# A software pipeline of a gated attention loop, re-staged from two units deep to four

### What is the reference?

```python
q, k = rope(x @ Wq.T), rope(x @ Wk.T)            # B=4, T=256, D=256; 16 heads of 128
s   = clip(x @ Ws1.T @ Ws2.T + bs2, -32, 32)     # 64 slots per head, Ws1 has rank 16
z   = cumlogsumexp(s, axis=time); es = exp(s); enz = exp(-z)
A   = tril(q @ k.T * DK ** -0.5)
ok  = enz * (A @ es)                             # scores of the slots
qv  = softmax(ok)
W2  = tril((qv * enz) @ es.T)                    # weights of the tokens
o   = W2 @ v                                     # v = x @ Wv.T, g = x @ Wg.T
x   = layernorm(x + (rms(o) * g_norm * silu(g)) @ Wo.T)
```

### What was edited?

TensorE's order in a step becomes: scores of unit u, token weights of u-1, slot scores of u, outputs of u-1, turned scores of u (all fp32); then slots of u+1, q and k of u+2, output projection of u-2, values and gates of u+1 (all fp32r); then the turned outputs of u-1 and turned probabilities of u. Token weights move to the banks 0 and 1, which q and k hold; slots move to bank 3. The rotated q and k and the inverse sums get two buffers. In the prologue q and k of unit 1 are projected ahead of the loop, the loads of the constants and of x are cut in parts and reordered, VectorE instead of GpSimd makes the low part of the first value weights, and s1 is split straight from PSUM, with no raw copy. The orders of the other engines follow.

```diff
@@ buffers, banks @@
-        rot = sb("rot", [P, 8 * 2 * T])
-        swq, swk, qcos, kcos, qsin, ksin, qr, kr = (rot[:, n * 2 * T:(n + 1) * 2 * T] for n in range(8))
+        rot = sb("rot", [P, 10 * 2 * T])
+        swq, swk, qcos, kcos, qsin, ksin, qr0, qr1, kr0, kr1 = (rot[:, n * 2 * T:(n + 1) * 2 * T] for n in range(10))
+        qr, kr = (qr0, qr1), (kr0, kr1)
-        enzT = sb("enzT", [P, T])
+        enzT = sb("enzT", [P, 2, T])
-        ps_q, ps_k, ps_s = ps[:, 0, :], ps[:, 1, :], ps[:, 0, :]
+        ps_q, ps_k, ps_s = ps[:, 0, :], ps[:, 1, :], ps[:, 3, :]
-        ps_aw = ps[:, 4:6, 0:384]
+        ps_a = ps[:, 4:6, 0:384]
-        S1_CHUNKS = ((6, slice(0, T)), (6, slice(T, 2 * T)), (7, slice(2 * T, 4 * T)))
+        S1_CHUNKS = ((6, slice(0, T)), (7, slice(T, 2 * T)), (1, slice(2 * T, 4 * T)))
+        def weight_banks(u):
+            return (4, 5) if u == LAST else (0, 1)
@@ loads @@
+                sp.dma_start(con[:, C_COS:C_TRI], consts[:, C_COS:C_TRI]).then_inc(ld_cos, 16)
+                sp.dma_start(xraw[:, :, T:2 * T], x_feat[:, :, T:2 * T]).then_inc(ld_x1, 16)
                 sp.dma_start(raw_tiles[:, :, W_VG], by_tile[:, :, W_VG]).then_inc(ld_wv0, 16)
                 sp.dma_start(wraw[:, W_S:W_END], w_pairs[0][:, W_S:W_END]).then_inc(ld_wv0, 16)
-                sp.dma_start(mrow[:, :, :], mask.broadcast_to([P, B, S2 // 4])).then_inc(ld_mask, 16)
-                sp.dma_start(con[:, :], consts).then_inc(ld_con, 16)
-                sp.dma_start(xraw[:, :, T:B * T], x_feat[:, :, T:B * T]).then_inc(ld_xr, 16)
+                sp.dma_start(con[:, C_TRI:C_END], consts[:, C_TRI:C_END]).then_inc(ld_con, 16)
+                sp.dma_start(xraw[:, :, 2 * T:B * T], x_feat[:, :, 2 * T:B * T]).then_inc(ld_xr, 16)
...
+                sp.dma_start(mrow[:, :, :], mask.broadcast_to([P, B, S2 // 4])).then_inc(ld_mask, 16)
@@ TensorE: waits @@
                 def project_q(n):
-                    after(pe, ve_sc, n)
+                    if n > 2:
+                        pe.wait_ge(ve_wt, 2 * (n - 3) + 1)
...
                 def turn_probs(u):
                     pe.wait_ge(ac_exp, u + 1)
+                    if u < LAST:
+                        pe.wait_ge(ve_cum, u + 2)
                 def token_weights(u):
                     pe.wait_ge(ve_qet, u + 1)
+                    if u + 2 < UNITS:
+                        pe.wait_ge(ve_qcos, u + 3)
+                        pe.wait_ge(ac_swq, u + 3)
+                        pe.wait_ge(ve_kcos, u + 3)
+                        pe.wait_ge(ac_swk, u + 3)
@@ TensorE: prologue @@
                 slot_inner(0)
-                pe.wait_ge(ld_con, 16)
-                for tt in range(TT):
-                    project_vg(0, tt)
-                pe.wait_ge(s1_ok, 2)
-                slots(0)
-                scores(0)
...
-                slot_inner(1)
-                slot_inner(2)
+                pe.wait_ge(x_ok, 2)
+                project_q(1)
+                project_k(1)
+                slots(0)
+                project_vg(0, 0)
+                project_vg(0, 1)
                 pe.wait_ge(ld_con, 16)
@@ TensorE: step(u) @@
-                    if u > 0:
-                        scores(u)
-                    project_q(u + 1)
-                    slot_scores(u)
-                    project_k(u + 1)
-                    turn_scores(u)
-                    slots(u + 1)
-                    if u > 0:
-                        turn_outputs(u - 1)
-                    project_vg(u + 1, 0)
-                    turn_probs(u)
-                    project_vg(u + 1, 1)
-                    if u == LAST - 1:
-                        turn_x1(0)
-                    token_weights(u)
-                    if u > 0:
-                        project_out(u - 1)
-                    outputs(u)
+                    scores(u)
+                    if u == 0:
+                        slot_inner(1)
+                    else:
+                        token_weights(u - 1)
                     slot_scores(u)
+                    if u == 0:
...
+                        slot_inner(2)
+                    else:
+                        outputs(u - 1)
                     turn_scores(u)
+                    if u == LAST - 1:
+                        project_out(u - 2)
                     slots(u + 1)
+                    if u + 2 < UNITS:
+                        project_q(u + 2)
+                        project_k(u + 2)
+                        if u > 1:
+                            project_out(u - 2)
+                    project_vg(u + 1, 0)
+                    project_vg(u + 1, 1)
                     if u > 0:
                         turn_outputs(u - 1)
                     turn_probs(u)
@@ TensorE: last_step @@
                     scores(LAST)
+                    token_weights(LAST - 1)
+                    slot_scores(LAST)
+                    outputs(LAST - 1)
+                    turn_x1(0)
+                    turn_scores(LAST)
+                    project_out(LAST - 2)
                     memory_scores(0, 0)
-                    slot_scores(LAST)
+                    turn_probs(LAST)
                     turn_outputs(LAST - 1)
-                    turn_scores(LAST)
                     memory_scores(0, 1)
-                    turn_probs(LAST)
-                    project_out(LAST - 1, [0])
                     token_weights(LAST)
-                    project_out(LAST - 1, [1])
+                    project_out(LAST - 1)
                     outputs(LAST)
@@ ScalarE: step(u) @@
+                    if u > 1:
+                        outputs_turned(u - 2)
                     off_diagonal(u)
...
+                        square(u - 1)
+                    exp_scores(u)
+                    exp_slots(u + 1)
+                    if u + 2 < UNITS:
+                        swap_q(u + 2)
...
+                        swap_k(u + 2)
...
                     square_sums(u)
+                    for tt in range(TT):
+                        gate_tanh(u + 1, tt)
+                        values(u + 1, tt)
@@ VectorE @@
                 def cumulate(n):
                     ve.wait_ge(ac_es, n + 1)
                     after(ve, ve_enz, n)
+                    if n > 0:
+                        ve.wait_ge(pe_okt, n)
...
+                    if u > 0:
+                        slot_weights(u - 1)
                     causal_scores(u)
...
+                    gates(u, 1)
+                    if u > 0:
+                        causal_weights(u - 1)
+                    scaled_scores(u)
...
                     if u > 1:
+                        low_outputs(u - 2)
+                    max_scores(u)
+                    clip(u + 1)
+                    if u > 0:
+                        mean_square(u - 1)
...
+                    if u + 2 < UNITS:
+                        times_cos(u + 2, ps_q, qcos, pe_q, po_qr, ve_qcos)
+                    cumulate(u + 1)
+                    if u > 0:
+                        gated(u - 1)
+                    if u + 2 < UNITS:
+                        times_cos(u + 2, ps_k, kcos, pe_k, po_kr, ve_kcos)
+                    inverse_sums(u + 1)
+                    if 1 < u < LAST - 1:
                         accumulate(u - 2)
...
                     gates(u + 1, 0)
@@ GpSimd: step(u) @@
...
                         inverse_root(u - 1)
...
+                    if u + 2 < UNITS:
+                        q_times_sin(u + 2)
+                        rotate_q(u + 2)
+                        rotate_k(u + 2)
```

More of the change, by code:

```diff
@@ L167, in decoder_layer @@
         ld_wq0, ld_wv0 = sem("ld_wq0"), sem("ld_wv0")
-        ld_xr, ld_mask = sem("ld_xr"), sem("ld_mask")
+        ld_x1, ld_xr, ld_mask, ld_cos = (sem("ld_" + n) for n in ("x1", "xr", "mask", "cos"))
         wq_hi, wk_hi, wv_hi, ws_hi, wo_scaled, wo_hi = (
@@ L173, in decoder_layer @@
         gn_ok, x0_hi, x_hi, x_ok = sem("gn_ok"), sem("x0_hi"), sem("x_hi"), sem("x_ok")
-        ws1_hi, ws1_ok, s1_mm, s1_full, s1_ok = (sem(n) for n in ("ws1_hi", "ws1_ok", "s1_mm", "s1_full", "s1_ok"))
-        s1_cp, s1_last = sem("s1_cp"), sem("s1_last")
+        ws1_hi, ws1_ok, s1_mm, s1_hi, s1_ok = (sem(n) for n in ("ws1_hi", "ws1_ok", "s1_mm", "s1_hi", "s1_ok"))
         pe_q, pe_k, pe_s, pe_vg, pe_a, pe_p, pe_okt, pe_qet, pe_w2, pe_o, pe_ogt, pe_wo = (
@@ L286, in project_q @@
                     p, b = divmod(n, B)
-                    after(pe, ve_sc, n)
+                    if n > 2:
+                        pe.wait_ge(ve_wt, 2 * (n - 3) + 1)
+                    elif n > 0:
+                        pe.wait_ge(ve_qcos, n)
+                        pe.wait_ge(ac_swq, n)
                     if b == 0:
@@ L294, in project_k @@
                     p, b = divmod(n, B)
-                    after(pe, ve_kcos, n)
-                    after(pe, ac_swk, n)
+                    if n > 2:
+                        pe.wait_ge(ve_wt, 2 * (n - 3) + 2)
+                    elif n == 2:
+                        pe.wait_ge(s1_ok, 6)
```

(188 more changed lines are left out.)

88 lines of the change are left out of this document (32 added, 56 removed).

### What does the profiler show before the change?

How to read it: one execution, slowest core, us unless ns; L and a number is a source line. 1 busy time by engine, 2 the same in 40 slices (tenths; PEclk the granted TensorE clock), 3 DMA queues, 4 the chain that set the end, 5 groups by cost and what they waited for, 6 DMA issues and landing times.

```text
span 531.4 us, 10737 instructions
## 1 busy us (share of the span) xinstructions
PE 507.1 (95%) x3602; PEld 444.1 (84%) x3602; DVE 426.3 (80%) x876; ACT 308.1 (58%) x845; POOL 268.8 (51%) x216
## 2 busy tenths in 40 slices
PE   4789999999999999999999999999999989899996
PEld 4668888888888888888888888888888857789895
DVE  2778888898888888888888888888888976767675
ACT  3646755575657565756665666566656543536533
POOL 1355664566457554845484548455745534212011
PEclk9899999999999999999999999999999998999999
DMA  7275020002000200020001001100000020000001
GB/s 250 101 279 223 1 84 3 21 1 85 1 21 1 86 0 21 2 86 4 17 14 74 21 2 43 43 22 2 1 1 2 0 80 1 1 1 22 20 1 39
DMA packets 5733, 22.31 MB, mean 42 GB/s; under 512 B 560, under 2 KB 1840, under 8 KB 4144
## 3 DMA queue, kind: packets, MB, share of 16 engines
q1 hardware_dynamic: 5680, 21.64, 11.4%
HBM read 20.59 MB, written 1.05 MB: 41 GB/s over the span
## 4 chain that ended last, share of the span: by engine, by line
PE 89%; DVE 3%; issue 2%; ACT 0%; POOL 0%; POOLq 0%; DVEq 0%; ACTq 0%
PE ps L278 51%; PE ps L333 5%; PE ps L366 4%; PE ps L343 3%; PE ps L380 3%; PE ps L382 3%; PE ps L381 3%; PE ps L473 3%; PE ps L389 3%; PE ps L334 2%; PE ps L450 2%; PE ps L367 1%; PE ps L357 1%; PE ps L351 1%; PE ps L345 1%
## 5 line engine op out<-in xcount | busy, mean ns | idle before, releaser
L1230 POOL TENSOR_TENSOR rot<-rot,con 128x512 f32<-128x512 f32 x64 | 82.0, 1282 | 74.8 <-ACT rot L591 72.2
L591 ACT ACTIVATE rot<-ps 64x512 f32<-64x512 f32 x128 | 76.0, 594 | 48.3 <-DVE rot L850 46.8
L278 PE MATMUL ps<-xh,wh 128*128 128x256 f32 x256 | 78.9, 308 | 6.5 <-DVE wl L938 6.5
L1251 POOL TENSOR_TENSOR rstd<-ss,con 128x4 f32<-128x4 f32 x32 | 32.6, 1019 | 81.7 <-DVE ss L912 81.7
L278 PE MATMUL ps<-xl,wh 128*128 128x256 f32 x256 | 72.9, 285 | 0.0
L278 PE MATMUL ps<-xh,wl 128*128 128x256 f32 x256 | 72.9, 285 | 0.0
L642 ACT ACTIVATE sq<-ps 128x512 f32<-128x512 f32 x32 | 19.1, 598 | 79.8 <-PE ps L382 79.8
L278 PEld LDWEIGHTS ps<-xh,wh 128*128 128x128 f32 x256 | 49.5, 193 | 11.8 <-DVE xl L963 6.5
L881 DVE RECIPROCAL enzT<-cum 128x256 f32<-128x256 f32 x32 | 56.1, 1753 | 1.1
L278 PE MATMUL ps<-wh,xh 128*128 128x512 f32 x128 | 55.5, 434 | 0.9 <-POOL wl L1255 0.9
L617 ACT ACTIVATE ee<-ps,nmx 128x64 f32<-128x64 f32 x128 | 38.5, 312 | 21.5 <-DVE nmx L893 21.2
(11 more groups left out here) (142 smaller groups left out, 1469.8 us busy)
## 6 DMA issues: line engine op xcount, KB each, us to landing
wraw<-w_pairs SPq DMA_DIRECT2D x7, 1088.0 KB, 5.0
woraw<-wo_pairs SPq DMA_DIRECT2D x8, 256.0 KB, 2.7
ctxf<-ctx_feat SPq DMA_DIRECT2D x1, 2048.0 KB, 7.6
ctxt<-ctx_tok SPq DMA_DIRECT2D x1, 2048.0 KB, 12.2
acc<-x_tok SPq DMA_DIRECT2D x1, 1024.0 KB, 9.5
w1raw<-w SPq DMA_DIRECT2D x1, 1024.0 KB, 14.1
rot<-w SPq DMA_DIRECT2D x1, 1024.0 KB, 4.9
ctxf<-x_feat SPq DMA_DIRECT2D x1, 768.0 KB, 9.3
```

Source lines behind the costliest of these rows:

```text
L278: mm = pe.matmul(o, a, b, start=first and n == 0, stop=last and n == len(ops) - 1)
L591: return act.activation(o, i, ACT.Copy)
L1230: po.tensor_tensor(heads(dst[:, :]), heads(src[:, :]), sin2, ALU.mult).then_inc(done, 1)
L1251: po.tensor_tensor(rstd[:, :], ss[:, :], con[:, C_HALF:C_HALF + 4], ALU.pow).then_inc(po_rstd, 1)
```

### How fast was the old version?

| | |
|---|---|
| median time (3 runs, 531.49 to 533.23) | 531.64 us |
| the profiled execution: its time, its span | 533.17 us, 531.4 us |
| TensorE (PE) busy in the span | 507.1 us (95%), 3602 matmuls |
| VectorE (DVE) busy | 426.3 us (80%) |
| ScalarE (ACT) busy | 308.1 us (58%) |
| GpSimd (POOL) busy | 268.8 us (51%) |
| mean granted TensorE clock | 0.992 of full |
| share of TensorE in the chain of waits that ended last | 89% |

### Did it help?

The edit cost 1.0% of the run time.

The changed kernel takes 537.93 us (median of 4; 537.29 to 539.30), the kernel before 531.93 us (531.49 to 533.23). The ratio is 1.0105, 95% interval 1.0086 to 1.0124: slower by about 1%. The profiled execution took 537.29 us, with a span of 534.7 us (from the first to the last instruction) and a mean granted clock of 0.992. It is the fastest of the four, and the profiled execution before (533.17 us) was near the slowest of its kernel: the two spans lie 3.3 us apart, the medians 6.0 us.

A forecast was written before the change was run, and what follows sets the result against it. The prediction took TensorE to bound the loop and summed 531.6 - 3 (loop) - 3 (prologue) - 1.5 (end) = 524.1 us, rounded up to 525 us for new small waits in steps 0 and 1. Its range was 516 to 536 us.

The forecast's parts named there:

- 3 us in the loop: Loop steps: fp32 pieces in one run save about 0.1 us a step, 3 us over 31 steps, perhaps nothing.
- 3 us in the prologue: Prologue, 15 to 30 us: unit 1's q and k fill the slot-row wait, cosines load early; about 3 us off.
- 1.5 us at the end: End, 420 to 440 us: the held-back output projection fills perhaps 1.5 us of 3.5 us idle on TensorE.
- The rival named for a slower time: Loop: VectorE's work before accumulate makes it 0.35 us late in 31 steps, costing 11 us, about 537 us; slower 0.20.

### Why was the prediction wrong?

It forecast 525 us, and faster with a chance of 0.70; the time is 537.93 us, slower by 1.05%, and outside its range. The main cause is the drain of the pipeline. The last two of 32 steps (30 and 31) took 37.35 us after the change and 31.13 us before, 6.2 us more, of which 0.8 us is work that the change only postpones to them; up to there the changed kernel had won about 2.0 us. With VectorE's order changed in step 30 alone, and that of ScalarE and VectorE in step 31 alone, 3.1 and 4.3 us came back; with both the kernel took 531.06 us, 0.4% less than the kernel before, which measured beside it took 533.24 us.

The forecast took off 3 us in the loop, 3 us in the prologue and 1.5 us at the end. By the two traces the loop from step 2 on won 1.1 us, the prologue with steps 0 and 1 about 1.0 us, and the end lost 5.4 us: together 3.3 us more, the difference of the spans. The medians differ by 6.0 us; the rest is treated under the clock below.

Point by point:

- That the held-back output projection fills 1.5 us of the idle time at the end: this is the step that failed. It counted the work that the deeper pipeline brings to the end, and not what it takes away. Q and k of the last unit are projected in step 29, so step 30 has nothing to stand between its slots and its values. The values need PSUM bank 2, which holds the outputs of unit 29 until VectorE has gated them, and TensorE waited 5.10 us for that gating. The order inside VectorE was in the diff: accumulate and the moments of x1 in front of the gating, 1.9 us. With the gating first the wait was 2.02 us.
- In step 31 TensorE waited 1.48 us behind ScalarE's 2.00 us copies of w1, and 2.14 us behind a normalisation on VectorE that took 2.46 us beside GpSimd, and 0.73 us alone. ScalarE reached the copies only at 429.30 us, where before it had done them from 425.54 us, inside step 30; and the change had put the normalisation ahead of the low outputs. Both waits were zero once the copies and the normalisation stood behind what TensorE waits for. The prediction did not look at these engines' orders in the last steps at all. In the kernel before, waits of 1.56 and 1.23 us for gated outputs and low outputs stood there (ending at 434.64 and 439.03 us); the change did remove the first, down to 0.39 us.
- The prologue was to bring 3 us. The 3.0 us wait for the slot rows did go, and the clock between 15 and 30 us rose from 0.89 to 1.00. But new waits came: 1.42 us for the low part of the value weights, which VectorE makes in 2.32 us at 16.0 us where GpSimd had been done at 12.8 us, 2.61 us for the masked scores of step 0 and 1.06 us for x. At the scores of unit 1 the kernel is 1.60 us ahead in time and 0.6 us in work (q and k of unit 2, 2.9 us, are done, token weights and outputs of unit 0, 2.3 us, are not): 2.2 us won. Step 1 gives 1.2 us of it back: it is only 0.17 us shorter than before although its output projection (1.4 us) is put off, for TensorE waits 1.16 us for the gated outputs of unit 0, the same wait for bank 2 as in step 30:

```profile
46.02 0.47 PE L281 MATMUL ps<-wh,xh 128*128 128x512 f32 x1 [1.16 <-DVE og L952]
```

About 1.0 us is left of the 3 us. That is a term of the sum taken from one wait, without asking what ends last when it is gone. No run took the prologue apart, so which of the new waits matters is argued only.
- The loop was to bring 0.1 us a step. From the scores of unit 2 to those of unit 30, 28 steps in which the same work is done before and after, it brought 1.1 us (363.61 us before, 362.53 us after), 0.04 us a step; without the one step that was 0.9 us longer, in which VectorE had a mask row (1.51 us) and the low part of the slot weights (0.99 us) besides, it is 0.07 us. The mechanism was right in part, and small: of the borders only the changes of tile shape, into and out of 64-row and 64-column tiles, show a cost, and this timeline of the changed kernel shows that they keep it among fp32 pieces too:

```profile
258.13 0.38 PE L351 MATMUL ps<-rot 128*128 128x128 f32 x2
258.44 0.71 PE L392 MATMUL ps<-qeT,es 64*128 64x256 f32 x4
258.98 0.39 PE L393 MATMUL ps<-qeT,es 64*128 64x128 f32 x4
259.43 0.65 PE L360 MATMUL ps<-at,es 128*64 128x256 f32 x4
259.88 0.42 PE L362 MATMUL ps<-at,es 128*64 128x128 f32 x4
260.23 0.49 PE L406 MATMUL ps<-val,wt 128*128 128x128 f32 x2
260.56 0.39 PE L407 MATMUL ps<-val,wt 128*128 128x128 f32 x2
260.78 0.39 PE L408 MATMUL ps<-val,wt 128*128 128x128 f32 x2
```

- The 64-row token weights start 0.31 us behind a matmul of 0.22 us, 0.09 us late. Coming back to full tiles, the first output matmul is followed after 0.33 us and the next after 0.22 us. The Trainium skill, on the page "TensorEngine Tiling (Array Packing)", section Key Properties, says that a change of tiling mode drains TensorE; these gaps agree with it, and price it at about 0.1 us. The kernel before went into and out of each of the two shapes, four changes a step; the changed one goes from one straight to the other (the four 128-column token weights take 0.45 us up to the slot scores, and 0.32 us where they were followed by a projection), so three are left. That this one change fewer is the 0.07 us is argued from the starts; no run shows it by itself. With one fp32 piece put back between two fp32r projections, a step took 12.93 us against 12.89 to 12.92 us, so the change of format as such is nearly free, and grouping by format had nothing large to win.
- The rival named for a slower time, VectorE coming 0.35 us late in each of 31 steps, gave about the right time (537 us) by the wrong mechanism. VectorE's order was at fault, but at the end, with 5.10 us in one step and 2.14 us in the next; between 200 and 350 us TensorE was busy for 149.31 of 150 us.
- The clock was not in the sum. In the 5.10 us wait it fell to half (1.2 GHz), about 2 us after TensorE had stopped, and stayed there for the first 3.7 us of the work behind the wait (the column behind the five busy times is the granted clock):

```profile
420.00:424.00 4.00, 0.09 (x1) 0.12 (x1) 3.90 (x13) 0.41 (x2) 1.72 (x2) 0.61 0.00 0
424.00:428.00 4.00, 4.00 (x10) 3.17 (x11) 2.19 (x4) 0.66 (x2) 0.00 (x0) 0.54 0.00 0
```

- The kernel before has such a stretch as well, from 440 to 444 us (0.57), so it is hardly a difference between these two traces. It is one between executions: the profiled one of the changed kernel has a span of 534.7 us at a clock of 0.992; its other three have spans of 536.1 to 537.5 us at 0.985 to 0.988. No trace of one of these three is on record. One comes near: the kernel with only the turned probabilities of steps 1 to 29 moved has the first and last steps of the changed kernel, and its traced execution has a span of 538.0 us at 0.986. In it the clock was at half also behind the 2.60 us wait of step 0 (0.50 from 28 to 30 us) and behind the 2.13 us wait of step 31 (0.50 from 448 to 450 us), where the changed kernel's trace has 1.00, and steps 0, 30 and 31 take 2.9 us more. That the missing 2.7 us of the median are such stretches fits these numbers and is not shown for the changed kernel itself.

### What carries over to other kernels?

When a loop is made deeper, cost its last steps as kernels of their own: list what each engine still has to do there, and what covers each chain once the work ahead has run out. A lead won in 30 steps (2.0 us here) was lost more than twice over in two (5.4 us). The first steps want the same look: step 1, which has no output projection yet, already showed the wait of step 30, at 1.16 us. And before pieces are regrouped to save on borders, read the distance between starts at each kind of border: here only the change of tile shape showed a cost clear of the noise.

### What the hardware did that was not expected

- The granted clock fell to half after waits of only about 2 us, and it could fall late: with VectorE's gating moved first in step 30, TensorE stood from 419.6 to 421.6 us at a full clock and was at half clock from about 422.6 to 426 us, while it was busy throughout. In the 5.10 us wait of the changed kernel it fell inside the wait, at about 420.9 us. The Trainium skill, page "TensorE: Matmul & The Clock Gate", part 1, says that "the default state is throttled, and activity releases the throttle"; the fall behind idle time agrees with that. That the fall can come when TensorE is busy again is seen only in the windows.
- The same wait did not always bring it. In the trace of the changed kernel the 2.14 us wait of step 31 left the clock at 1.00; with VectorE's gating of step 30 moved, the same wait of 2.14 us was followed by 0.50 (444 to 446 us). The 2.6 us wait of step 0 likewise left 1.00 in the first trace and 0.50 (28 to 30 us) in the second.
- VectorE's normalisation of one x1 (two SBUF instructions of 128x256) took 2.46 us while GpSimd made the low part of w1 in SBUF (2.35 us from 441.60 us), and 0.73 us when it had been moved behind that. Of the two instructions the first took 2.13 us and ended at 444.1 us, where GpSimd's ended at 443.95 us; the second took 0.40 us. The Trainium skill, page "GPSIMD Engine Reference", section Specifications, says that GpSimd shares SBUF interfaces with VectorE, with contention for some VectorE instructions; this pair of durations agrees; whether this instruction is one of those, the trace does not say.
